# Per-mode values on 128 rows, the down weights' maximum between two masks, own banks and row buffer for the last FFN tile

## What was changed

The log values, A_imag and C are now turned on TensorE first, so that the whole chain of per-mode operations runs on 128 rows (N modes of two heads) of 32 values, 96 wide with all 64 values of log_dt for the exponential; the four turns and their copy at the end of the chain go. In the turns with down weights, the maximum for turn i+1 is taken between the two masks of turn i, where it was taken for turn i+2 behind the last maximum of y. The last FFN tile sums its down product in two banks of its own and waits for its turned pieces one by one, its residual rows are loaded early into a buffer of their own, and it is stored in two halves of the columns.

```diff
-    logs = sb([H2, P + 2])
-    a_im = sb([H2, P])
-    c_in = sb([H2, P, 2])
-    e_n = sb([H2, P + 2])
-    e_r = sb([H2, P + 2])
-    e_p = sb([H2, P + 2])
-    e_bits = sb([H2, P + 2], I32)
-    cols = sb([P, 4, H2])
+    log_rows = sb([H2, P])
+    a_rows = sb([H2, P])
+    c_rows = sb([H2, P, 2])
+
+    cols = sb([P, 4 * H2 + H])
+    a_im, c_re, c_im = (cols[:, k * H2:(k + 1) * H2] for k in range(3))
+    logs = cols[:, 3 * H2:4 * H2 + H]
+    e_n = sb([P, H2 + H])
+    e_r = sb([P, H2 + H])
+    e_p = sb([P, H2 + H])
+    e_bits = sb([P, H2 + H], I32)
...
-    small = scratch[0:H2, 6 * size:6 * size + 22 * P].rearrange("p (k n) -> p k n", k=22)
+    small = scratch[:, 6 * size:6 * size + 22 * H2].rearrange("p (k n) -> p k n", k=22)
...
-        return cols[:, k, :].unsqueeze(2).to_broadcast([P, H2, R])
+        return s(k).unsqueeze(2).to_broadcast([P, H2, R])
 
 
...
     def on_sync(sp):
-        sp.dma_start(logs[:, 0:P], log_A_real.rearrange("(a b) n -> a (b n)", b=2)).then_inc(loaded, 16)
-        sp.dma_start(logs[:, P:P + 2], log_dt.rearrange("(a b) -> a b", b=2)).then_inc(loaded, 16)
-        sp.dma_start(a_im[:], A_imag.rearrange("(a b) n -> a (b n)", b=2)).then_inc(loaded, 16)
-        sp.dma_start(c_in[:], C.rearrange("(a b) n two -> a (b n) two", b=2)).then_inc(loaded, 16)
+        sp.dma_start(log_rows[:], log_A_real.rearrange("(a b) n -> a (b n)", b=2)).then_inc(loaded, 16)
...
 
-        dve.wait_ge(loaded, 64)
+        dve.wait_ge(in_turned, 1)
+        tick(dve.tensor_copy(cols[:, 0:4 * H2], ps_cols[:]))
+        dve.wait_ge(dt_loaded, 16)
 
         ln2_hi, ln2 = 0.693145751953125, math.log(2.0)
...
-        tick(dve.tensor_scalar(s(A_RE), e_p[:, 0:P], -1.0, None, ALU.mult))
+        tick(dve.tensor_scalar(s(A_RE), e_p[:, 0:H2], -1.0, None, ALU.mult))
         reached["real"] = count[0]
         for hp in range(2):
             half = slice(hp * N, hp * N + N)
-            step = e_p[:, P + hp:P + hp + 1]
-            tick(dve.tensor_scalar(small[:, A, half], small[:, A_RE, half], step, None, ALU.mult))
-            tick(dve.tensor_scalar(small[:, BB, half], a_im[:, half], step, None, ALU.mult))
+            step = e_p[half, H2 + hp:H2 + H:2]
+            tick(dve.tensor_tensor(small[half, A, :], small[half, A_RE, :], step, ALU.mult))
+            tick(dve.tensor_tensor(small[half, BB, :], a_im[half, :], step, ALU.mult))
...
-        reached["small"] = count[0]
-
-
-        dve.wait_ge(cols_done, 1)
-        tick(dve.tensor_copy(cols[:], ps_cols[:]))
 
         for kind in range(2):
-            tick(dve.tensor_tensor(decay[:, kind], over(0), powers[:, kind], ALU.mult))
+            tick(dve.tensor_tensor(decay[:, kind], over(A), powers[:, kind], ALU.mult))
         reached["decay"] = count[0]
...
+                tick(dve.tensor_tensor(phase[:, kind, hs], over(FRAC)[:, hs], powers[:, kind, hs], ALU.mult))
             tick(dve.tensor_scalar(turns[:, :, hs], phase[:, :, hs], ROUND, ROUND, ALU.add, ALU.subtract))
...
-        pool.wait_ge(const_step, 2)
-        pool.affine_select(out=ident[:], in_=ident[:], compare_op=ALU.not_equal, fill=1.0, base=0,
-                           pattern=[[-1, P]], channel_multiplier=1).then_inc(const_step, 1)
-        pool.affine_select(out=last_one[:], in_=last_one[:], compare_op=ALU.not_equal, fill=1.0,
-                           base=-(R - 1), pattern=[[1, R]], channel_multiplier=0).then_inc(const_step, 1)
-        pool.wait_ge(const_step, 3)
+        pool.wait_ge(ident_ready, 1)
         pool.tensor_copy(identb[:], ident[:]).then_inc(consts_ready, 1)
 
-        pool.wait_ge(loaded, 64)
         pool.wait_ge(dve_step, reached["real"])
-        c_re, c_im = c_in[:, :, 0], c_in[:, :, 1]
-        for out, left, right in ((NORM, s(A_RE), s(A_RE)), (N_IM, a_im[:], a_im[:]),
-                                 (W_RE, c_re, s(A_RE)), (C0, c_im, a_im[:]),
-                                 (W_IM, c_im, s(A_RE)), (C1, c_re, a_im[:])):
...
     def on_tensor(pe):
+        pe.wait_ge(ident_ready, 1)
+        pe.wait_ge(loaded, 48)
+        for k, rows in enumerate((a_rows[:], c_rows[:, :, 0], c_rows[:, :, 1], log_rows[:])):
+            last = pe.transpose(ps_cols[:, k * H2:(k + 1) * H2], rows, ident[0:H2, 0:H2])
+        last.then_inc(in_turned, 1)
         pe.wait_ge(consts_ready, 1)
-        pe.wait_ge(dve_step, reached["small"])
-        for k, src in enumerate((A, FRAC, CT_RE, CT_IM)):
-            last = pe.transpose(ps_cols[:, k, :], s(src), ident[0:H2, 0:H2])
-        last.then_inc(cols_done, 1)
...
                 scale_y(i - 1)
             if gate_stage(i) and has(i, GU_ITERS - 1):
                 scale_w(i + 1, 1 - par)
+            elif not gate_stage(i) and has(i, WEIGHT_ITERS - 1):
+                scale_w(i + 1, 1 - par)
             mask_y(i, par, 1)
 
             last_one = isinstance(i, int) and i == TILES - 1
...
             if gate_stage(i) and has(i, GU_ITERS - 2):
                 first_max(i + 2, par)
-            elif not isinstance(i, int) or DOWN_FIRST - 2 <= i < WEIGHT_ITERS - 2:
-                scale_w(i + 2, par)
 
...
     spare = [chunk[:, 2 * F + k * W:2 * F + (k + 1) * W] for k in range(3)]
     g_buf = spare[0:2]
     u_buf = (spare[2], sb("u_more", [P, W]))
...
+    ps_last = banks[6:8]
 
     s_down_loaded = sem("s_down_loaded")
...
@@ -1039,13 +1045,17 @@
 
         for t in range(TILES):
             body(t, t % 2)
+        for hh in range(2):
+            sp.dma_start(res_last[hh * B:(hh + 1) * B, :], x[:, 2 * (TILES - 1) + hh, :]).then_inc(last_loaded, 16)
         for j in range(PAIRS):
             turn_h(TILES - 1, j)
-        for t in (TILES - 2, TILES - 1):
-            store(t)
-            sp.wait_ge(out_stored, 32 * t + 32)
-            if t + 1 < TILES:
-                load_res(t + 1)
+        store(TILES - 2)
+        for o in range(HALVES):
+            sp.wait_ge(out_ready, HALVES * (TILES - 1) + o + 1)
+            for hh in range(2):
+                sp.dma_start(out[:, 2 * (TILES - 1) + hh, o * W:(o + 1) * W],
+                             res_last[hh * B:(hh + 1) * B, o * W:(o + 1) * W]).then_inc(out_stored, 16)
+        sp.wait_ge(out_stored, 32 * (TILES - 1) + 32 * HALVES)
 
     def on_tensor(pe, turn_last_max, spread_last_inv):
...
@@ -1064,23 +1074,28 @@
         def down(t):
             if not later(t, 1):
                 pe.wait_ge(pack["y_masked"], 2 * TILES)
-            last_one = isinstance(t, int) and t == TILES - 1
-            turned = h_t_last if last_one else h_t
-            if not last_one:
-                pe.wait_ge(h_moved, 16 * PAIRS * t + 16 * PAIRS)
+            pe.wait_ge(h_moved, 16 * PAIRS * t + 16 * PAIRS)
             edge = F - (FC - 1) * P
             for o in range(HALVES):
                 if later(t, 1):
                     pe.wait_ge(out_ready, HALVES * t - HALVES + o + 1)
                 for c in range(FC - 1):
-                    if last_one and o == 0 and c % (W // P) == 0:
-
-                        pe.wait_ge(last_moved[c // (W // P)], 16)
-                    pe.matmul(ps_o[o][:], turned[:, c, :], wd[:, c, o * W:(o + 1) * W], start=(c == 0), stop=False)
+                    pe.matmul(ps_o[o][:], h_t[:, c, :], wd[:, c, o * W:(o + 1) * W], start=(c == 0), stop=False)
             for o in range(HALVES):
                 rows = slice(o * edge, (o + 1) * edge)
-                pe.matmul(ps_o[o][:], turned[rows, FC - 1, :], wd[rows, FC - 1, o * W:(o + 1) * W],
+                pe.matmul(ps_o[o][:], h_t[rows, FC - 1, :], wd[rows, FC - 1, o * W:(o + 1) * W],
                           start=False, stop=True).then_inc(down_done, 1)
+
+        def down_last():
+            for o in range(HALVES):
+                for c in range(FC):
+                    if o == 0 and c % (W // P) == 0:
+
+                        pe.wait_ge(last_moved[c // (W // P)], 16)
+                    width = min(P, F - c * P)
+                    last = pe.matmul(ps_last[o][:], h_t_last[0:width, c, :], wd[0:width, c, o * W:(o + 1) * W],
+                                     start=(c == 0), stop=(c == FC - 1))
+                last.then_inc(down_done, 1)
 
         def body(t, par):
...
         run(pe, body)
-        down(TILES - 1)
...
-
-            dve.wait_ge(res_loaded, 32 * t + 32)
+            last_one = isinstance(t, int) and t == TILES - 1
+            into, sums = (res_last, ps_last) if last_one else (res, ps_o)
+
+            if last_one:
+                dve.wait_ge(last_loaded, 32)
+            else:
+                dve.wait_ge(res_loaded, 32 * t + 32)
             for o in range(HALVES):
                 cols = slice(o * W, (o + 1) * W)
                 dve.wait_ge(down_done, HALVES * t + o + 1)
-                dve.scalar_tensor_tensor(out=ps_o[o][:], in0=ps_o[o][:], scalar=h_s[:, par:par + 1], in1=s_down[o][:],
+                dve.scalar_tensor_tensor(out=sums[o][:], in0=sums[o][:], scalar=h_s[:, par:par + 1], in1=s_down[o][:],
```

(59 more changed lines are left out.)

## The computation

```python
dt = exp(log_dt); A = -exp(log_A_real) + 1j * A_imag; dtA = A * dt[:, None]
Ct = Cc * (exp(dtA) - 1.0) / A
K = 2.0 * einsum('hn,hnl->hl', Ct, exp(dtA[:, :, None] * arange(L))).real
y = causal_conv(x, K) + x * D[:, None]           # by FFT in the reference
y = y * (arange(L) < length[:, None])[:, None, :]

def fake_quant(t, axis):
    s = max(max(abs(t), axis) / 127, 1e-8)
    return clip(round(t / s), -128, 127) * s
def qlinear(x, w):
    return einsum('bsh,oh->bso', fake_quant(x, -1), fake_quant(w, 1))
out = x + qlinear(silu(qlinear(y, w_gate)) * qlinear(y, w_up), w_down)
```

## Baseline

| what | us |
|---|---|
| time, median of 3 runs | 1293.69 (1293.44 to 1293.96) |
| profiled execution: its time, its span | 1293.44, 1291.6 |
| busy: TensorE, VectorE, ScalarE, GpSimd | 1234.5, 920.2, 405.4, 339.0 |
| per-mode values on VectorE, first to last operation on 32 rows | 3.89 to 22.18 |
| first convolution product starts | 50.66 |
| end of the turning of the second piece of the down weights, turn 23 and turn 30 | 288.3 and 369.0 |
| from the turned maximum of the token scales to VectorE's reading of it; from that to the next operation | 0.15; 1.13 |
| start of the maximum of 2752 weights a row to the start of their rounding | 3.44 |
| first FFN product starts | 382.3 |
| last down product: first half, second half of the columns, each | 4.75 |
| last addition ends to the end of the span | 4.2 |
| TensorE's granted clock over the span | 0.997 |

### Its profile

How to read it: one execution, slowest core, us unless ns; L and a number is a source line. 1 busy time by engine, 2 the same in 40 slices (tenths; PEclk the granted TensorE clock), 3 DMA queues, 4 the chain that set the end, 5 groups by cost and what they waited for, 6 DMA issues and landing times.

```text
span 1291.6 us, 19618 instructions
## 1 busy us (share of the span) xinstructions
PE 1234.5 (96%) x6559; PEld 671.8 (52%) x6654; DVE 920.2 (71%) x1543; ACT 405.4 (31%) x588; POOL 339.0 (26%) x318
## 2 busy tenths in 40 slices
PE   2699999998999999999999999999999999999996
PEld 0577777776765444444444444444444444444443
DVE  7789888887878655666665666676566676556664
ACT  2454554544532222322222222222222222223221
POOL 2233344334521121221112222112222111212210
PEclk9999999999999999999999999999999999999999
DMA  3499999988962323233322332332223333232333
GB/s 102 131 276 293 286 287 296 276 270 277 296 200 79 73 63 71 67 73 79 81 70 63 71 71 69 79 87 63 66 68 75 71 83 78 63 71 67 73 72 88
DMA packets 140745, 162.23 MB, mean 126 GB/s; under 512 B 104668, under 2 KB 104878, under 8 KB 139438
## 3 DMA queue, kind: packets, MB, share of 16 engines
q1 hardware_dynamic: 140718, 161.88, 46.0%
HBM read 113.28 MB, written 25.49 MB: 107 GB/s over the span
## 4 chain that ended last, share of the span: by engine, by line
PE 88%; DVE 6%; DMA 3%; issue 2%; SPq 1%; ACT 1%; POOL 0%; ACTq 0%; DVEq 0%; POOLq 0%
PE bank L1059 45%; PE bank L1079 21%; PE bank L847 16%; PE bank L833 2%; PE bank L864 2%; DMA wide<-in_L_ffn_w_down 2%; PE bank L1082 1%; PE bank L873 1%; DVE w_max L743 0%; SPq L1021 0%; DMA chunk<-k_rev 0%; DVE chunk L1121 0%; DMA tail<-in_x 0%; DVE chunk L1111 0%; DVE tail L797 0%
## 5 line engine op out<-in xcount | busy, mean ns | idle before, releaser
L1059 PE MATMUL bank<-wgu,rows 128*128 128x512 bf16 (+1 forms) x3009 | 596.9, 356 | 3.3
L1059 PEld LDWEIGHTS bank<-wgu,rows 128*128 128x128 bf16 x3072 | 291.2, 98 | 308.5 <-issue 6.8
L1111 DVE SCALAR_TENSOR_TENSOR chunk<-bank,sx_all,wide 128x512 f32<-128x512 f32 (+1 forms) x288 | 198.5, 708 | 251.1 <-PE bank L1059 251.1
L1210 POOL TENSOR_TENSOR w_int<-chunk,rounder 128x512 bf16<-128x512 f32 x186 | 174.7, 954 | 689.2 <-ACT chunk L1186 686.5
L1180 ACT ACTIVATE chunk<-chunk 128x512 f32<-128x512 f32 x192 | 112.4, 585 | 589.7 <-DVE chunk L1111 589.7
L1079 PE MATMUL bank<-wd,tail 128*128 128x512 bf16 x1271 | 284.3, 379 | 1.6
L847 PE MATMUL bank<-chunk 128*128 128x512 f32 (+7 forms) x1024 | 264.7, 412 | 1.5 <-DMA chunk<-k_rev 1.5
L847 PEld LDWEIGHTS bank<-chunk 128*128 128x128 f32 x1024 | 176.7, 191 | 87.6 <-issue 55.4
L1079 PEld LDWEIGHTS bank<-wd,tail 128*128 128x128 bf16 x1302 | 126.9, 98 | 146.3
L631 POOL TENSOR_TENSOR w_int<-wide,rounder 128x1024 bf16<-128x1024 f32 (+1 forms) x68 | 135.3, 1999 | 219.4 <-ACT wide L663 156.7
L1186 ACT ACTIVATE chunk<-chunk,h_inv 128x512 f32<-128x512 f32 x192 | 118.4, 664 | 80.4 <-DVE h_inv L1132 80.4
(11 more groups left out here) (138 smaller groups left out, 594.8 us busy)
## 6 DMA issues: line engine op xcount, KB each, us to landing
chunk<-k_rev SPq DMA_DIRECT2D x64, 512.0 KB, 6.8
tail<-in_x SPq DMA_DIRECT2D x64, 256.0 KB, 3.8
out_x<-tail SPq DMA_DIRECT2D x64, 256.0 KB, 3.2
wide<-in_L_ffn_w_gate SPq DMA_DIRECT2D x22, 512.0 KB, 6.8
wide<-in_L_ffn_w_up SPq DMA_DIRECT2D x22, 512.0 KB, 8.7
wide<-in_L_ffn_w_down SPq DMA_DIRECT2D x8, 1376.0 KB, 9.6
rows<-in_x SPq DMA_DIRECT2D x32, 256.0 KB, 6.3
chunk<-in_x SPq DMA_DIRECT2D x32, 256.0 KB, 6.8
```

The costliest lines, as they stand in the source:

```text
L1059: last = pe.matmul(bank[:, 0:n], xq[:, par, c, :], wgu[:, NC - 1 - c, first + cols.start:first + cols.stop], start=(c == 0), stop=(c == NC ...
L1111: dve.scalar_tensor_tensor(out=buf[j % 2][:, 0:n], in0=bank[:, 0:n], scalar=sx, in1=s[:, cols], op0=ALU.mult, op1=ALU.mult).then_inc(gu_sc ...
L1210: pool.tensor_tensor(h_int[:, piece(j)], h[:, par, piece(j)], rounder[:].to_broadcast([P, n]), ALU.subtract).then_inc(h_int_ready, 1)
```

## On the chip

The kernel needs nearly the same time, 0.32% less.

The changed kernel takes 1290.13 us (median; 1288.5 to 1293.98) where the kernel before takes 1293.7. The ratio is 0.9968, with a 95% interval of 0.9957 to 0.9978: faster by 0.32%, or 4.1 us (the two medians by themselves differ by 3.6 us). The profiled execution of the changed kernel is one of its longest, 1293.98 us with a span of 1292.2 us, so its end can't be set against that of before; its stages can.

A forecast was written before the change was run, and what follows sets the result against it. TensorE was taken to set the time in nearly the whole span, so only its waits could change. Terms of -5.2, about +5.7 and -3.6 us sum to -3.1 us, giving 1290.6 us; range 1285.5 to 1295.5 us.

The forecast's parts named there:

- The head: Ahead of the first convolution: VectorE's per-mode chain falls from 18.3 to about 13 us, shifting all that follows; -5.2 us.
- The down weights: Eight turns with down weights: the 5.25 us load stall goes, a loop of 12.1 us replaces it; about +5.7 us.
- The tail: Behind the last FFN product: no 1.65 us wait for banks, residual early, end near 1288.1 us; -3.6 us.
- way to the slow side: Turns with down weights: TensorE, idle nearly 2 us, runs its next products slower, some 1 us a turn; 1297 us.

The follow-up runs named there:

- head alone: Kernel before with only the per-mode values on 128 rows of 32 values: 1290.3 us against 1294.66, ratio 0.9964.
- tail alone: Kernel before with only the last FFN tile's own banks and row buffer: 1290.11 us against 1294.66, ratio 0.9966.
- head and tail: Changed kernel with the down weights' maximum put back to its old place: 1286.09 us against 1295.36 for the kernel before, ratio 0.9937.

## Afterwards

### Why the forecast of 1290.6 us held, and where its terms were off

The main cause of the 4.1 us: two parts of the change gain and one loses. The head alone takes 4.7 us off, the last tile's own banks and buffer alone take 4.4 us off, and the new place of the down weights' maximum alone costs 4.7 us. Their sum is -4.4 us, and the whole change measures -4.1 (ratio 0.9968, 95% interval 0.9957 to 0.9978). Each of the four ratios has an interval of 1.3 to 2 us to either side. With the maximum put back to its old place the changed kernel runs at 0.9937 of before. The forecast had -5.2, -3.6 and +5.7, together -3.1. The mechanism of each part was right; that the sum came so near owes something to luck, as the head gained less than forecast and the other two parts did better than forecast.

**The head (-5.2 forecast, -4.3 in the profile, -4.7 by the ratio of the head alone).** The forecast was that a serial chain of small VectorE operations costs less with 32 than with 128 values a row. It does: a product went from 0.28 to 0.19 us (0.18 was forecast), a reciprocal from 0.94 to 0.35. A quarter of the width gives only a third off a product, because some 0.16 us of it don't depend on the width: from 32 to 128 values it grows by 0.09 us. The Trainium skill has this in "VectorE: DVE Perf Modes", section on the TRN2 errata, as (N + 151) / 0.96 ns for an fp32 addition of two tensors. Used for a product, as an estimate, it gives 0.19 and 0.29 us; both durations here agree with it within about 0.01 us. The chain took 13.5 us, where 13 was forecast from 18.3. What was missed stands ahead of it. The load of C, issued at the same time as before, landed 2.4 us after its issue and not 1.7, and the turning waits for it. Two places ahead of it in the queue log_dt now goes to 128 rows, 32 KB instead of 0.2, and takes 3.0 us instead of 1.7; that this held up C was not tried. So the chain began at 5.65 us and not at 5.1, as the forecast's equal exchange of the turning at its end for one at its start would have had it. The forecast also let the whole shift reach the end. With the head alone nine runs show that it does (1290.3 us against 1294.66), but single executions don't always: between the first convolution and turn 22, the last turn ahead of the down weights, eight profiles take 226.8 to 232.1 us, and in the profile of the changed kernel the 4.3 us were gone by turn 22.

**The down weights (+5.7 forecast, +4.7 alone and +4.0 within the whole).** The forecast was that the 5 us stall on a load goes, and a loop within each turn takes its place: TensorE turns two pieces of the weights, only then the token maximum; VectorE takes the token scales, only then the weights' maximum; ScalarE rounds, GpSimd converts, and the pieces of the next turn wait for that. It was put at 12.1 us a turn. It measures 11.6 to 12.1, mean 11.9, in the changed kernel and with this part of the change alone, with a wait of VectorE of about 2 us for the turned token maximum in every turn. That the link through the token scales is what closes it was shown by taking it away: with the maximum ahead of the token scales, and still between the masks, the turns take 10.4 to 11.1 us. The forecast was 0.2 us a turn too long: GpSimd's two pieces took 3.74 to 3.79 us, and 4.04 in one turn, not 4.20, while the other steps together took 0.2 us longer than forecast. The first of these turns was put at 1.6 us longer than before and was 1.1 us longer. The price was also compared with turns of 11.5 us, the mean of the one profile of before, with one turn of 17.4 us among them. In the other three kernels with the old order (head alone, tail alone, head and tail) that turn takes 15.6, 15.5 and 13.8 us. From turn 22 to turn 30 the old order takes 91.4, 89.6, 88.7 and 88.9 us in four profiles, the new one 94.9 us in both of its profiles. So the old stall varies by 3.6 us between profiles of kernels whose code is the same in these turns, and the loop that replaced it is long but steady. Against the four profiles the new order costs 3.5 to 6.2 us; the 4.7 and 4.0 us by the ratios lie between.

**The stall that the loop hides.** With the maximum ahead of the token scales and so the loop opened, the load of the third down tile became the limit again, in one turn of 16.9 us, and the time fell by 2 us (0.9952 of before, beside 0.9968), with overlapping intervals, where 7 to 10 were expected. The load was late because the DMA queue waited for a small store to land ahead of issuing it; with that store moved, the load was issued 3.3 us earlier in its turn, the wait for it fell from 3.64 to 0.28 us, the turn took 11.9 us and the time fell to 0.992 of before. The load took 10.3 us either way, so the stall went by the order in the queue. The kernel before and the changed kernel wait for this store too, 2.3 and 2.5 us. What the move gives with the maximum in its old place was not tried.

**The tail (-3.6 forecast, -3.8 in the profile, -4.4 by the ratio of the tail alone).** The forecast was that the end of the last product and not the residual's load would set the end, and that the product would run at the pace at which its turned pieces land. The first half was done 6.4 us behind the down product of tile 30, the last but one, and 6.35 was forecast. The second half took 4.9 us, and 4.75 was forecast. The span ended 16.2 us behind that product of tile 30 instead of 20.0; 16.6 was forecast. The last store is half as wide, and its end came 3.3 us after the last addition instead of 4.2, where 4.0 was assumed.

**The forecast's way to the slow side, 1297 us.** TensorE, idle nearly 2 us a turn, would run slow after it. It didn't: its longest wait in these turns is 1.2 us, the 16 products of a convolution take 4.11 us in them as elsewhere, and the granted clock is 1.00 in each stretch of 20 us from 286 to 366 us, where before, in which TensorE idled 5.05 us ahead of 308.1 us, had 0.91 from 306 to 326, and took 5.50 us for the first 16 products behind that wait.

### What to carry over

A maximum, a rounding or a scale moved between two steps of a loop inherits the waits of everything ahead of it in its engine's order: write down the loop from one engine to the next and back, with durations, and compare it with the turn's length. A stall that a change removes may be only covered by a slower loop; take the loop away and the stall is back, and it is then worth asking what stood ahead of the load in its queue. And split a change of several parts before judging it, as here one part took back half of what the others gave.

### What the runs showed of the hardware

GpSimd's subtraction and VectorE's rounding of y, both of 128x1024 with all operands in SBUF, seem not to run at the same time. In the kernel before, GpSimd's two pieces take 4.20 us and the rounding beside them 1.17 us:

```profile
293.05 4.20 POOL L631 TENSOR_TENSOR w_int<-wide,rounder 128x1024 bf16<-128x1024 f32 x2 [4.64 <-ACT wide L669]
...
294.32 1.17 DVE L797 TENSOR_SCALAR tail<-tail 128x1024 bf16<-128x1024 f32 x1
```

After, the pieces start as VectorE ends its rounding and begins a maximum. They take 3.74 us, and the rounding 0.69 us:

```profile
297.17 0.69 DVE L800 TENSOR_SCALAR tail<-tail 128x1024 bf16<-128x1024 f32 x1
...
297.76 3.74 POOL L634 TENSOR_TENSOR w_int<-wide,rounder 128x1024 bf16<-128x1024 f32 x2 [6.59 <-ACT wide L672]
297.78 1.96 DVE L790 TENSOR_REDUCE tail<-tail 128x128 f32<-128x1024 f32 x1
```

The times fit two instructions that take turns. In the kernel before, GpSimd's first piece ends at 294.90 us and the rounding 0.59 us later, at 295.49. In the turns where GpSimd starts at 282.65 and at 308.88 us, the rounding takes 1.51 and 1.04 us, and again it ends 0.59 us behind the first piece. The second piece then takes 2.34 us, where it takes 1.89 in the kernel after. VectorE's product ahead of the rounding, with one input in a PSUM bank, takes 1.22 us beside GpSimd and 1.21 without it. That the one instruction holds up the other was read from the times alone. The Trainium skill says in "GPSIMD Engine Reference", section "Key points", that GpSimd shares its SBUF interfaces with VectorE and contends with instructions that have two SBUF inputs or run in a two-port mode; that the product is not slowed agrees with it, and no run here shows the mode of the rounding.
